# The last layer's rows brought into node order by a walk of one-hot products

**Profiler page.** The page is one execution under the profiler, slowest core; times in us unless marked ns, Lnnn a source line. Parts: engine busy times, 40 slices in busy tenths (PEclk is TensorE's granted clock), DMA queues, the critical chain, the costliest instruction groups (busy, mean ns, idle before and its releaser), DMA issues. The chain is left out here.

```text
span 3989.4 us, 32485 instructions
## 1 busy us (share of the span) xinstructions
PE 2100.7 (53%) x9590; PEld 1530.9 (38%) x9590; DVE 2132.7 (53%) x5051; ACT 814.2 (20%) x2047; POOL 2897.3 (73%) x2945
## 2 busy tenths in 40 slices
PE   1990006666588888367699986666652111111111
PEld 0220004444466767366466664555541111111111
DVE  4997817777766666699433333888861111111111
ACT  0001203333223222122233332333320000000000
POOL 5777777777577777188777775777757777777777
PEclk9995555555578788666799997666665555555555
DMA  4003514444422222122244443333320000000000
GB/s 109 14 14 105 160 44 125 128 130 133 124 53 64 61 66 61 36 80 80 86 142 146 144 143 94 104 102 102 103 87 17 16 17 18 18 18 17 19 19 13
DMA packets 252822, 300.57 MB, mean 75 GB/s; under 512 B 63116, under 2 KB 151590, under 8 KB 252620
## 3 DMA queue, kind: packets, MB, share of 16 engines
q1 hardware_dynamic: 164834, 254.84, 20.2%
q0 software_dynamic: 87808, 43.64, 8.0%
HBM read 164.65 MB, written 135.88 MB: 75 GB/s over the span
## 5 line engine op out<-in xcount | busy, mean ns | idle before, releaser
L366 POOL DMA_INDIRECT dest_ring<-x,dst_index x392 | 407.5, 1040 | 155.2 <-issue 118.8
L366 POOL DMA_INDIRECT l1a_ring<-table,table_index x392 | 393.8, 1004 | 143.2 <-issue 119.2
L366 POOL DMA_INDIRECT l2b_ring<-table2b,table_index x392 | 382.1, 975 | 147.7 <-issue 119.1
L2064 POOL DMA_INDIRECT out<-l_out,store_rows x392 | 392.0, 1000 | 119.4 <-issue 119.4
L366 POOL DMA_INDIRECT l_ring<-table,table_index x392 | 373.2, 952 | 143.3 <-issue 119.1
L366 POOL DMA_INDIRECT l_ring<-table,src_index x392 | 381.2, 972 | 126.1 <-issue 119.2
L366 POOL DMA_INDIRECT l2a_ring<-table,table_index x392 | 373.0, 952 | 122.5 <-issue 119.2
L429 DVE TENSOR_TENSOR_SCAN l_alone<-same,bank 128x256 f32<-128x256 bf16 x98 | 66.9, 683 | 672.7 <-PE bank L411 672.7
L411 PE MATMUL bank<-ident,l_ring 128*128 128x128 f32 x98 | 33.7, 448 | 716.8 <-DMA l_ring<-table,table_index 716.8
L411 PEld LDWEIGHTS bank<-ident,l_ring 128*128 128x128 f32 x98 | 14.2, 204 | 731.1 <-DMA l_ring<-table,table_index 731.1
L411 PE MATMUL bank<-ident,l_rows 128*128 128x128 f32 x98 | 33.7, 447 | 455.3 <-ACT l_rows L1061 455.3
(11 more groups left out here) (356 smaller groups left out, 6397.4 us busy)
## 6 DMA issues: line engine op xcount, KB each, us to landing
table<-dest_table SPq DMA_DIRECT2D x49, 264.0 KB, 3.3
l_n_h<-table SPq DMA_DIRECT2D x49, 264.0 KB, 3.1
dest_xin<-x SPq DMA_DIRECT2D x49, 256.0 KB, 3.0
l_n_x<-x SPq DMA_DIRECT2D x49, 256.0 KB, 4.0
nodes_after<-l_n_x SPq DMA_DIRECT2D x49, 256.0 KB
table<-l_n_out SPq DMA_DIRECT2D x49, 256.0 KB, 3.0
l1a_attr<-edge_attr SPq DMA_DIRECT2D x49, 256.0 KB, 3.3
edge_gaps<-l1a_gap SPq DMA_DIRECT2D x49, 256.0 KB
```

The lines of the kernel that those rows point to most:

```text
L366: pool.indirect_dma_start(out=ring[:, slot, q, :], out_offset=None, in_=table, in_offset=bass.IndirectOffsetOnAxis(ap=index[:, n * Q + q:n ...
L2064: pool.indirect_dma_start(out=d["out"], out_offset=bass.IndirectOffsetOnAxis(ap=k.store_rows[:, c.n, q:q + 1], axis=0), in_=out[:, c.slot, ...
```

**Starting point.**

| | us |
|---|---|
| median of 3 runs | 3990.22 (3979.54 to 3993.91) |
| the profiled execution | 3991.16 |
| its span | 3989.4 |
| GpSimd (POOL) busy | 2897.3 (73%) |
| VectorE (DVE) busy | 2132.7 (53%) |
| TensorE (PE) busy, weight loads (PEld) | 2100.7 (53%), 1530.9 (38%) |
| ScalarE (ACT) busy | 814.2 (20%) |

**Reference program.**

```python
def _L3_gnn_ref(feature, src, dst, W, bias):
    src_all = jnp.concatenate([src, loops])      # loops: every node to itself
    dst_all = jnp.concatenate([dst, loops])
    inv_sqrt_deg = jax.lax.rsqrt(deg)            # deg: in-degree with the loop
    h = jnp.einsum('ni,oi->no', feature * inv_sqrt_deg, W)
    agg = jax.ops.segment_sum(h[src_all], dst_all, num_segments=n)
    return jax.nn.relu(agg * inv_sqrt_deg + bias)

x = x + _L0_gnn_ref(h, L0_gnn_W, src, dst)       # sum
x = x + _L1_gnn_ref(h, edge_attr3_2x32, ...)     # attention, two heads
x = x + _L2_gnn_ref(h, edge_index, ...)          # two rounds of mean
h = jnp.maximum(_layernorm(x, axis=-1), 0.0)
x = x + _L3_gnn_ref(h, src, dst, L3_gnn_W, L3_gnn_bias)
```

**Modification.** The finished rows of the last layer stay in on-chip memory (`state`) and are no longer scattered. A walk of STEPS = TE + TN - 1 steps goes over the TE = 392 edge tiles and the TN = 784 node tiles: each step takes one edge tile and one node tile and multiplies a one-hot matrix (128 x 128, of which edge is the last of which node) with the tile's rows (128 x 32). 16 steps make a block. A scan along the block carries a node's row over steps, ScalarE picks each node tile's result at its last step, and VectorE puts it over the node rows that are read back, where the node has edges; whole chunks then go to the output with plain DMAs. Which tiles a step has is counted out on VectorE during the first pass of layer 2 and loaded into registers. Node n lies in row (n mod 128) * 784 + n div 128 of all the tables. In layer 0 and in both passes of layer 2 the work on nodes runs three turns ahead of that on edges. The diff, cut to its core:

```diff
+LEAD = 3
+STEP = 16
+ACCS = 28
+HOTS = 3
...
+    def nodes(self, by=0):
+
+        return self.late(by - LEAD)
+
+
+def skewed(NC, depth, lead=0):
+
+    for t in range(-lead, NC + depth):
...
+        k.TE, k.TN = NC * Q, NC * NODE_COLS
+        k.STEPS = k.TE + k.TN - 1
+        k.BLOCKS, k.PLANS, k.PICKS = -(-k.STEPS // STEP), -(-k.STEPS // P), -(-k.TN // P)
...
+def row_of_node(dve, order, cols, node, low, high, row):
+
+    order.note(dve.tensor_scalar(low, node, P - 1, None, ALU.bitwise_and))
+    order.settle(dve.tensor_scalar(high, node, 7, None, ALU.arith_shift_right))
+    order.settle(dve.scalar_tensor_tensor(row, low, float(cols), high, ALU.mult, ALU.add))
...
                         pool.wait_ge(*k.rows_ready.at(c - SLOTS + 1))
+                pool.wait_ge(*k.planned.at(1))
+                for g in range(k.PLANS):
+                    pool.indirect_dma_start(out=k.step_ends[:, g, :], out_offset=None, in_=k.end_nodes,
+                                            in_offset=bass.IndirectOffsetOnAxis(ap=k.step_tile[:, g:g + 1], axis=0)
+                                            ).then_inc(k.ends_gathered.sem, 16)
...
-                for turn in skewed(NC, LATEST):
-                    for c in turn.late(2):
+                for turn in skewed(NC, LATEST, LEAD):
+                    for c in turn.nodes(2):
...
+                    if turn.at == 3:
+                        dve.wait_ge(*k.plan_loaded.at(3))
+                        order.settle(dve.tensor_tensor(plan.start[:], plan.low[:], plan.count[:], ALU.add))
+                    if 4 <= turn.at < 4 + k.PLANS:
+                        dve_count(dve, order, plan, plan.start, turn.at - 4, plan.tiles[:, turn.at - 4:turn.at - 3])
+                    if 4 + k.PLANS <= turn.at < PLANNED:
+                        at = turn.at - 4 - k.PLANS
+                        dve_count(dve, order, plan, plan.low, at, plan.lasts[:, at:at + 1])
+                    if turn.at == PLANNED:
+                        dve_plan(dve, k, order, plan)
...
+def step_turns(k):
+    turns = []
+    for b in range(k.BLOCKS):
+        ready = min((b * STEP + STEP - 1) // Q, k.NC - 1) + 1
+        turns.append(max(ready, turns[-1] + 1) if turns else ready)
+    return turns
+def node_block(k, c):
+    return min((c * NODE_COLS + NODE_COLS - 1 + k.TE - 1) // STEP, k.BLOCKS - 1)
+def load_list(eng, name, row, top):
+
+    registers = [eng.alloc_register(f"{name}_{n}") for n in range(row.shape[1])]
+    eng.load(registers, row)
+    return [bass.RuntimeValue.of_register_unchecked(r).with_bounds(min_val=0, max_val=top) for r in registers]
...
-                for turn in skewed(NC, 2):
-                    for c in turn.late(0):
-                        if c.slot_again:
-                            pool.wait_ge(*k.columns_ready.at(c.n - SLOTS + 1))
-                        gather(pool, k, k.t3, ring, k.table_index, c.n, c.slot)
-                    for c in turn.late(2):
-                        pool.wait_ge(*k.e_out.at(c.n + 1))
-                        pool.sem_inc(k.gather_started.sem, 1)
-                        for q in range(Q):
-                            pool.indirect_dma_start(
-                                out=d["out"], out_offset=bass.IndirectOffsetOnAxis(ap=k.store_rows[:, c.n, q:q + 1], axis=0),
-                                in_=out[:, c.slot, q, :], in_offset=None, bounds_check=k.NP - 1, oob_is_err=False
-                            ).then_inc(k.scattered[c.slot].sem, 16)
-                wait_ring(pool, k.scattered, NC)
+                for c, slot, i in chunks(NC, ring=SLOTS):
+                    if c >= SLOTS:
+                        pool.wait_ge(*k.columns_ready.at(c - SLOTS + 1))
+                    gather(pool, k, k.t3, ring, k.table_index, c, slot)
+
+            @block.scalar
+            def _(act):
+                act.wait_ge(*k.lists_loaded.at(4))
+                for c in range(NC):
+                    if c >= RING:
+                        act.wait_ge(*k.chosen.at(c - RING + 1))
+                    act.wait_ge(*k.steps_summed.at(node_block(k, c) + 1))
+                    at = load_list(act, f"slot{c}", slots[c:c + 1, :], ACCS * LINE - LINE + STEP - 1)
+                    for n in range(NODE_COLS):
+                        last = act.activation(picks[:, c % RING, n, :], acc_all[:, bass.ds(at[n], F, STEP)], ACT.Copy)
+                    last.then_inc(k.picked.sem, 1)
 
             @block.tensor
             def _(pe):
-                for turn in skewed(NC, 0):
-                    for c in turn.late(0):
+                state = k.state[:].rearrange("p c (q f) -> p (c q) f", f=F)
+                pe.wait_ge(*k.shifted.at(1))
+                for g in range(k.PLANS):
+                    last = pe.transpose(steps[g // 4][:, g % 4 * P:(g % 4 + 1) * P], k.step_ends[:, g, :], k.ident[:])
+                last.then_inc(k.turned.sem, 1)
+                pe.wait_ge(*k.lists_loaded.at(4))
+                pe.wait_ge(*k.turned_used.at(1))
+                for turn in range(turns[-1] + 1):
+                    for c in Turn(NC, turn).late(0):
                         pe.wait_ge(*k.gathered[c.slot].at(c.slot_uses + 1))
                         pe_turn(pe, k, ring[:, c.slot, :, :].rearrange("p q f -> p (q f)"), columns
                                 ).then_inc(k.columns_ready.sem, 1)
@@ -2082,43 +2289,128 @@
                             pe.matmul(projected[:, at], s.sums[:, at], k.ident[:], start=True, stop=False)
                             last = pe.matmul(projected[:, at], k.ident[:], own[:, c.place, at], start=False, stop=True)
                         last.then_inc(k.projected.sem, 1)
+                    for b in [b for b, at in enumerate(turns) if at == turn]:
+                        pe.wait_ge(*k.e_out.at(min((b * STEP + STEP - 1) // Q, NC - 1) + 1))
+                        pe.wait_ge(*k.hot_ready.at(b + 1))
+                        if b >= BANKS:
+                            pe.wait_ge(*k.steps_summed.at(b - BANKS + 1))
+                        at = load_list(pe, f"row{b}", rows[b:b + 1, :], k.TE - 1)
+                        for n in range(STEP):
+                            last = pe.matmul(steps[b % BANKS][:, n::STEP], hot[:, b % HOTS, n, :],
+                                             flat(state[:, bass.ds(at[n], 1), :]), start=True, stop=True)
+                        last.then_inc(k.merged.sem, 1)
...
+                def one_hot(b):
+                    if b >= HOTS:
+                        dve.wait_ge(*k.merged.at(b - HOTS + 1))
+                    dve.tensor_tensor(hot[:, b % HOTS, :, :], count[:].unsqueeze(1).to_broadcast([P, STEP, P]),
+                                      spread(targets[:, b * STEP:(b + 1) * STEP], STEP, P), ALU.is_equal
+                                      ).then_inc(k.hot_ready.sem, 1)
+
+                    if b >= HOTS:
+                        dve.wait_ge(*k.steps_summed.at(b - HOTS + 1))
+                    order.note(dve.tensor_copy(flags[:, b % HOTS, :].rearrange("p (f s) -> p f s", s=STEP),
+                                               keep[:, b * STEP:(b + 1) * STEP].unsqueeze(1).to_broadcast([P, F, STEP])))
+
+                def sum_steps(b):
+
+                    first = steps[b % BANKS][:, 0::STEP]
+                    dve.wait_ge(*k.merged.at(b + 1))
+                    if b:
+                        dve.wait_ge(*k.steps_summed.at(b))
+                        before = acc[:, (b - 1) % ACCS, STEP - 1::STEP]
+                        order.settle(dve.scalar_tensor_tensor(first, before, keep_first[:, b:b + 1], first, ALU.mult, ALU.add))
+                    if b >= ACCS:
+                        dve.wait_ge(*k.picked.at(b - ACCS + 1))
+                    dve.tensor_tensor_scan(acc[:, b % ACCS, :], flags[:, b % HOTS, :], steps[b % BANKS][:], 0.0, ALU.mult, ALU.add
+                                           ).then_inc(k.steps_summed.sem, 1)
+
+                def choose(c):
+
+                    dve.wait_ge(*k.picked.at(c + 1))
+                    dve.wait_ge(*k.base_loaded[c % BASES].at(c // BASES + 1))
+                    has = k.has_edges[:, c * NODE_COLS:(c + 1) * NODE_COLS]
+                    dve.copy_predicated(base[:, c % BASES, :, :], spread(has, NODE_COLS, F), picks[:, c % RING, :, :]
+                                        ).then_inc(k.chosen.sem, 1)
...
+                chosen = 0
+                for turn in range(turns[-1] + 1):
+                    for c in Turn(NC, turn).late(0):
                         dve_scan_alone(dve, k, s, c.n, columns)
                         dve_scan(dve, k, c.n, columns, carry, s.sums[:])
                         dve.wait_ge(*k.projected.at(c.n + 1))
                         order.settle(dve.tensor_tensor(t[:], projected.rearrange("p (q f) -> p q f", f=F),
-                                                       spread(flat(k.inv_sqrt_deg[:, bass.ds(c.n, 1), :]), Q, F), ALU.mult))
```

(119 more changed lines are left out.)

248 lines of the change are left out of this document (169 added, 79 removed).

**Effect.** Run time went down by 3.6%.

| | before | after |
|---|---|---|
| median, us | 3991.73 (3979.54 to 3993.91, 4 runs) | 3845.29 (3842.25 to 3851.47, 4 runs) |
| ratio to before | | 0.9641, 95% interval 0.9618 to 0.9664 |
| span of the profiled execution, us | 3989.4 | 3849.3 |
| first gather of the last layer, us | 2977.5 | 2957.6 |
| last layer, from there to the end, us | 1011.9 | 891.7 |

A forecast was written before the change was run, and what follows sets the result against it. GpSimd's issue of gathers and scatters was taken to bound the last layer. With the walk it takes 540 + 325 + 20 = 885 us, 127 less; 3990 - 127 - 15 (earlier node work) = 3848, said as 3855 us (3760 to 3985).

The forecast's parts named there:

- GpSimd as the bound, and 0.51 ms for the scatters: Last layer: GpSimd issues 392 gathers and 392 scatters, 0.491 + 0.510 ms, and nothing else is near its limit.
- A tail of 50 blocks, because the schedule is fixed: Walk in the last layer: about 24 of 74 blocks run beside the gathers and 50 after them, 325 us.
- 6.5 us a block, because a busy TensorE has its clock raised: Walk's products on TensorE: 8 us a block at clock 0.50, taken as 6.5 since being busy should raise the clock.
- The 4.2 us a block that the forecast gave for a high clock: Walk's products on TensorE: a weight load of 128 ns at granted clock 0.94 would make a block 4.2 us.
- At most 6 us a block for VectorE: Walk's VectorE work: one-hots 3.4, scan 1.5 and small operations 1 us, at most about 6 us a block.
- 540 us beside the gathers, because TensorE's chain and a block take 22 us for two chunks: Last layer beside the gathers: two chunks need 22 us against 20 us of gathers, so 540 us for 49 chunks.
- 20 us of set-up and drain: Last layer: set-up and drain add 20 us to the gathers' part and the tail.
- 15 us from the node work three turns ahead, the plan's ten gathers hidden: Drains ahead of the next gathers: 5 us saved in each of three; the plan's ten gathers, 12.5 us, fit in one.
- The strongest way to the other side, register loads that hold up each block: Walk: half clock and register loads, 10.5 us a block, tail 525, gathers' part 600, kernel about 4108 us; slower given 0.14.

**Why the prediction was right, and which steps were off.**

The prediction said 3855 us (3760 to 3985), with faster at 0.78; the kernel took 3845.3 us against 3991.7, ratio 0.9641 (0.9618 to 0.9664).

**The main cause.** The last layer was bounded by GpSimd, which issued 392 gathers and 392 scatters one after the other. The walk takes the scatters off it. With the scatters simply left out, the kernel took 3487 us, and the last layer of its profile 504 us less than before. The walk gives 348 us of that back as a tail of products behind the gathers and 38 us beside them (526.3 us from the first gather's start to the last's, against 488.6), so that the last layer fell from 1011.9 to 891.7 us; 19.9 us more were gained ahead of it by the earlier node work: with that alone taken back, the last layer started 21.9 us later.

**GpSimd as the bound, and 0.51 ms for the scatters.** Right. Without them the last layer was its gathers (488.6 us from first to last start) and a drain, 507.9 us in all.

**A tail of 50 blocks, because the schedule is fixed.** Right but for one block: the 24th is due in the last chunk's turn, where TensorE's program has it behind that chunk's own products. The first product behind the last chunk's projection began at 3492.5 us, and 1,634 passes, 51 blocks of 6.83 us, followed in 348.4 us. Another 8.4 us went to the last scan, picks and store. TensorE set this pace: with half of the products left out (everything else kept) a block took 4.44 us and the kernel 3711 us.

**6.5 us a block, because a busy TensorE has its clock raised.** The step failed and its number was right by chance. The granted clock stayed at 0.50 (1.2 GHz) through 356.8 us in which TensorE was busy for 348.4, and the weight loads were recorded at 333 ns there, against 198 ns for loads of the same shape at a granted clock of 0.97. The pass was shorter than forecast: 0.213 us (348.4 us for 1,634 of them), where the forecast had taken 0.25 from the kernel before, whose four passes for the carry between chunks took 1.0 us with their waits in it. 32 x 0.213 = 6.83 us, for 6.5 predicted and 8 for a low clock by those rows. The 4.2 us a block that the forecast gave for a high clock should be 32 x 128 ns = 4.1, and its 128 ns are a mean over weight loads of all shapes; what a block takes at the high clock no run shows. VectorE would then be the limit at 4.44 us a block, as it was with half of the products, so the low clock cost at most 51 x 2.39 = 122 us (an estimate). The Trainium skill says otherwise ("TensorE: Matmul & The Clock Gate", "The HAM clock gate"): the gate opens when TensorE has been busy and closes when it idles. This tail disagrees, and the measurement decides. A full TensorE row is no promise of the high clock here: a stretch of layer 2, with mixed products, had 0.97 with TensorE busy for 361 of 400 us; the tail, with f32 products only, had 0.50 without a gap. What keeps the clock low in the tail was not tried and stays open.

**At most 6 us a block for VectorE.** Right as a bound, and high: 2.28 us of one-hots, 1.22 of scan, 0.70 of the copy over the node rows, 0.28 of flags and 0.27 of the addition, which ran in 4.44 us a block where VectorE was the limit. The estimate from 425 ns for 256 elements had given 3.4 us for the 2,048 one-hot elements.

**540 us beside the gathers, because TensorE's chain and a block take 22 us for two chunks.** The mechanism was wrong. It took 526 us from the first gather's start to the last's, and GpSimd never waited for a free slot. TensorE had time to spare: it waited 81.5 us for gathered rows, some 2.5 us in each two chunks of 21.4 us. Their chain and a block thus took about 19 us, 12 and 6.8, where the forecast had 13, 8 and the block's scan on top. With half of the products left out the gathers' part was still 523.2 us. GpSimd was slowed in another way: a gather issued while VectorE writes the one-hot matrices takes up to 2.36 us instead of 0.94, a cost that the forecast didn't have. With those matrices left out beside the gathers (products and traffic kept), the last layer's gathers fell from 408.1 to 373.5 us, the last layer from 891.7 to 857.1 and the kernel from 3845 to 3806 us. The forecast held here only because a chain that never bounded was priced at about what the slowed gathers cost, which was luck. The Trainium skill ("SBUF — State Buffer", "SBUF: two separate sides") says that VectorE and GpSimd have one pair of ports in common, that the operation which gets the pair keeps it to its end, and that beside an operation of VectorE in a two-port mode the descriptors of GpSimd's DMAs have to wait. The trace agrees with the waiting: the gather ended 0.8 us after the one-hots, nearly its whole 0.94 us. Whether that port is the cause no run here shows.

**20 us of set-up and drain.** Right in the sum, with other parts. The 14 us from the first gather to the first transposition answer to the set-up and didn't delay GpSimd; what counted was 8.6 us from the last gather's start to the end of the last chunk's projection and 8.4 us at the end: 17 us.

**15 us from the node work three turns ahead, the plan's ten gathers hidden.** Right in kind, small in size: 24 us. With the lead set to 0 and all else kept the kernel took 3868.9 us, against 3845.3. The waits ahead of layer 1, of layer 2's second pass and of the last layer fell from 24.0, 28.5 and 24.2 us to 15.9, 5.2 and 17.7, and were 24.7, 18.6 and 24.3 without the lead. The plan's ten gathers (some 12 us) stand in the second: with them GpSimd still waited 5.2 us there, so they cost nothing.

The strongest way to the other side, register loads that hold up each block, didn't come about: TensorE showed no gap between blocks (51 blocks in 348.4 us are 6.83 us each, which is 32 passes of 0.213), and with half of the products a block with all its 16 loads took 4.44 us.

Term by term for the last layer: predicted 540 + 325 + 20 = 885 us; measured 526.3 + 348.4 + 8.6 + 8.4 = 891.7 us. The two large terms missed by 14 us and 23 us in opposite directions, which partly cancel. The whole kernel was summed to 3848 us and then said as 3855 without a reason for the 7 us.

**What to carry to other kernels.**

When a queue of DMAs is the bound, work of other engines that replaces half of it is paid in full wherever it doesn't run beside the rest: here 23 of 74 blocks did, and the other 51 took back 348 of the 504 us. Count how many blocks a fixed schedule leaves behind the last gather, and price each at the engine that is full there, at the low clock unless rows of the same kind of product show the high one. The schedule here lets a block wait as if all its steps took edge tiles, while only 392 of the 1,175 steps take a new one; TensorE was idle for 200.8 of the 534.9 us beside the gathers, room for up to 29 blocks of 6.83 us (an estimate; a schedule that follows the real order was not tried). Look also at what new VectorE work of one long operation does to DMAs that GpSimd issues: 25 operations of 2.3 us cost 35 us on the critical path while VectorE itself had time to spare (254.4 of 534.9 us busy).

**What the runs showed of the hardware.**

- TensorE's granted clock stayed at 0.50 for 348 us of f32 products of 128 x 128 by 32 columns that followed each other without a gap; each product was two passes, and a pass took 0.213 us.
- A gather of 128 rows issued by GpSimd took 0.94 us alone and up to 2.36 us beside one VectorE operation of 2.28 us that writes 2,048 f32 elements in each of 128 partitions from two inputs in on-chip memory. 25 such operations took the mean of the last layer's gathers from 953 to 1041 ns.
- ScalarE made 16 copies of 32 elements, each at an address in a register, in 2.43 us, though the mean recorded for one was 246 ns: neighbouring ones overlap.
- Recorded durations on VectorE overlap a little as well: 4.75 us of them fitted in a block of 4.44 us.
